# Another order of the four engines' call lists in the last stage of a fused four-layer kernel

### What does this kernel compute?

```python
def attn_layer(x, Wqkv, qs, ksc, Wo):          # x: (b, n, 128), 16 heads of 64
    q, k, v = split_heads(x @ Wqkv)
    q, k = l2norm(q) * qs, l2norm(k) * ksc
    q = q * cos * scale + rotate_half(q) * sin * scale
    k = k * cos / scale + rotate_half(k) * sin / scale
    sim = einsum(q, [previous window, own window] of k) * 8      # windows of 32
    attn = softmax(where(mask, -max, sim))
    return merge_heads(attn @ v2) @ Wo

def ffn_layer(x, g, bln, W1, b1, W2, b2):
    xn = (x - mean(x)) / sqrt(var(x) + 1e-5) * g + bln
    a, gate = split(xn @ W1 + b1)                                # 341 each
    return a * gelu(gate) @ W2 + b2

for i in range(6):
    x = attn_layer(shift_tokens(x), ...) + x
    x = ffn_layer(shift_tokens(x), ...) + x
```

### What does the change do?

Only the order of calls in the lists of TensorE, ScalarE, VectorE and GpSimd changes, and the offsets of the alignment directives with them. No operation, tile, wait or semaphore is added or taken away, though a call may move from the end of one pair's list to the head of the next (`length` of "k1", `sums` of "q0a", `total`). Between the first and the third Gelu, ScalarE's list had the square of a projection "q0a"; it now has the copy of "v1a". On VectorE, `total(2 * i, 1)` and `share(2 * i, 1)` now stand after `scale(2 * i, 0)`; on GpSimd, `sine` of "k0" of the next turn comes ahead of `cosine` of "q0". The core of the diff:

```diff
-        PLACE = {"q0a": (166, 46), "q0b": (45, 69), "k0a": (102, 89), "k0b": (122, 126), "v0a": (134, 160), "v0b": (169, 178),
-                 "q1a": (176, 185), "q1b": (65, 192), "k1a": (99, 208), "k1b": (106, 107), "v1a": (114, 115), "v1b": (35, 159)}
+        PLACE = {"q0a": (146, 38), "q0b": (25, 45), "k0a": (73, 65), "k0b": (93, 106), "v0a": (101, 114), "v0b": (149, 158),
+                 "q1a": (165, 165), "q1b": (45, 181), "k1a": (78, 188), "k1b": (86, 78), "v1a": (222, 95), "v1b": (23, 130)}
...
             project_out(2 * i + 1)
+            project(2 * i + 4, "k0a")
             turn_qk(2 * i + 3, 0, 3)
-            project(2 * i + 4, "k0a")
             centre(2 * i + 1)
+            project(2 * i + 4, "k0b")
+            project(2 * i + 4, "v0a")
+            variance(2 * i + 1)
             turn_qk(2 * i + 3, 1, 0)
-            project(2 * i + 4, "k0b")
-            variance(2 * i + 1)
-            project(2 * i + 4, "v0a")
             scores(2 * i + 3, 0)
             turn_qk(2 * i + 3, 1, 1)
             turn_p(2 * i + 2, 0)
...
+            values(2 * i + 2, 1)
             project(2 * i + 4, "v1a")
-            values(2 * i + 2, 1)
             ffn_gate(2 * i + 1, 0)
+            project_out(2 * i + 2)
             ffn_gate(2 * i + 1, 1)
-            project_out(2 * i + 2)
+            ffn_gate(2 * i + 1, 2)
+            ffn_up(2 * i + 1, 0)
             project(2 * i + 4, "v1b")
-            ffn_gate(2 * i + 1, 2)
-            project(2 * i + 5, "q0a")
-            ffn_up(2 * i + 1, 0)
             ffn_up(2 * i + 1, 1)
             ffn_up(2 * i + 1, 2)
-            centre(2 * i + 2)
+            project(2 * i + 5, "q0a")
             project(2 * i + 5, "q0b")
             turn_qk(2 * i + 4, 0, 0)
-            variance(2 * i + 2)
+            centre(2 * i + 2)
             project(2 * i + 5, "k0a")
             turn_qk(2 * i + 4, 0, 1)
+            variance(2 * i + 2)
...
         def act(i):
-            length(2 * i + 2, "k1")
             gelu(2 * i - 1, 0)
             gelu(2 * i - 1, 1)
+            value(2 * i + 2, "v1a")
+            gelu(2 * i - 1, 2)
             squared(2 * i + 3, "q0a")
-            gelu(2 * i - 1, 2)
             value(2 * i + 2, "v1b")
...
             exponent(2 * i + 3, 0)
-            squared(2 * i + 4, "k1a")
-            squared(2 * i + 4, "k1b")
-            value(2 * i + 4, "v1a")
             output(2 * i + 2, 1)
             exponent(2 * i + 3, 1)
+            squared(2 * i + 4, "k1b")
+            length(2 * i + 4, "k1")
...
         def dve(i):
-            sums(2 * i + 2, "q0a")
             sums(2 * i + 2, "q0b")
+            bounded(2 * i + 2, "q0")
+            total(2 * i, 0)
+            norm(2 * i + 2, "q0a")
             share(2 * i, 0)
-            bounded(2 * i + 2, "q0")
-            total(2 * i, 1)
-            norm(2 * i + 2, "q0a")
+            norm(2 * i + 2, "q0b")
             residual(2 * i - 1)
-            norm(2 * i + 2, "q0b")
             scale(2 * i, 0)
             sums(2 * i + 2, "k0a")
+            total(2 * i, 1)
+            share(2 * i, 1)
             sums(2 * i + 2, "k0b")
             bounded(2 * i + 2, "k0")
             normal(2 * i - 1)
-            share(2 * i, 1)
             norm(2 * i + 2, "k0a")
             norm(2 * i + 2, "k0b")
+            scale(2 * i, 1)
             hidden(2 * i + 1, 0)
-            scale(2 * i, 1)
...
         def pool(i):
             cosine(2 * i, "k1")
+            add(2 * i, "k1")
             sine(2 * i + 1, "q0")
-            add(2 * i, "k1")
...
             sine(2 * i + 2, "q0")
+            sine(2 * i + 2, "k0")
             cosine(2 * i + 2, "q0")
-            sine(2 * i + 2, "k0")
+            cosine(2 * i + 2, "k0")
             add(2 * i + 2, "q0")
-            cosine(2 * i + 2, "k0")
+            add(2 * i + 2, "k0")
             sine(2 * i + 2, "q1")
-            add(2 * i + 2, "k0")
```

More of the change, by code:

```diff
@@ L2758, in turn_back @@
                     mm.then_inc(z_turned.sem)
+            scores(2 * i + 2, 0)
             turn_qk(2 * i + 2, 1, 0)
-            scores(2 * i + 2, 0)
             project(2 * i + 3, "v0b")
             project(2 * i + 3, "q1a")
+            turn_qk(2 * i + 2, 1, 1)
             project(2 * i + 3, "q1b")
-            turn_qk(2 * i + 2, 1, 1)
             project(2 * i + 3, "k1a")
@@ L2768, in pe @@
             values(2 * i + 1, 0)
+            project(2 * i + 3, "k1b")
             turn_qk(2 * i + 2, 1, 3)
-            project(2 * i + 3, "k1b")
             project(2 * i + 3, "v1a")
+            scores(2 * i + 2, 1)
             turn_qk(2 * i + 3, 0, 0)
             turn_p(2 * i + 1, 1)
-            scores(2 * i + 2, 1)
+            project(2 * i + 3, "v1b")
             turn_qk(2 * i + 3, 0, 1)
-            project(2 * i + 3, "v1b")
             project(2 * i + 4, "q0a")
@@ L2792, in pe @@
             project(2 * i + 4, "v0b")
+            turn_qk(2 * i + 3, 1, 2)
             project(2 * i + 4, "q1a")
-            turn_qk(2 * i + 3, 1, 2)
             values(2 * i + 2, 0)
@@ L2798, in pe @@
             turn_p(2 * i + 2, 1)
+            project(2 * i + 4, "k1a")
             scores(2 * i + 3, 1)
-            project(2 * i + 4, "k1a")
             project(2 * i + 4, "k1b")
+            values(2 * i + 2, 1)
             project(2 * i + 4, "v1a")
-            values(2 * i + 2, 1)
             ffn_gate(2 * i + 1, 0)
+            project_out(2 * i + 2)
             ffn_gate(2 * i + 1, 1)
-            project_out(2 * i + 2)
+            ffn_gate(2 * i + 1, 2)
+            ffn_up(2 * i + 1, 0)
             project(2 * i + 4, "v1b")
-            ffn_gate(2 * i + 1, 2)
-            project(2 * i + 5, "q0a")
-            ffn_up(2 * i + 1, 0)
             ffn_up(2 * i + 1, 1)
             ffn_up(2 * i + 1, 2)
-            centre(2 * i + 2)
+            project(2 * i + 5, "q0a")
             project(2 * i + 5, "q0b")
             turn_qk(2 * i + 4, 0, 0)
-            variance(2 * i + 2)
+            centre(2 * i + 2)
             project(2 * i + 5, "k0a")
             turn_qk(2 * i + 4, 0, 1)
+            variance(2 * i + 2)
             turn_back(2 * i + 1, range(FINAL - 1))
@@ L2823, in pe @@
             project(2 * i + 5, "k0b")
+            project(2 * i + 5, "v0a")
+            turn_qk(2 * i + 4, 0, 3)
             turn_p(2 * i + 3, 0)
-            turn_qk(2 * i + 4, 0, 3)
-            project(2 * i + 5, "v0a")
         def act(i):
@@ L2942, in gelu @@
                     a.preload_act_table_set(EXP_LN)
-            length(2 * i + 2, "k1")
             gelu(2 * i - 1, 0)
             gelu(2 * i - 1, 1)
+            value(2 * i + 2, "v1a")
+            gelu(2 * i - 1, 2)
             squared(2 * i + 3, "q0a")
-            gelu(2 * i - 1, 2)
             value(2 * i + 2, "v1b")
-            centred(2 * i)
             squared(2 * i + 3, "q0b")
             turned(2 * i + 2, 0, 0)
+            centred(2 * i)
+            turned(2 * i + 2, 0, 1)
+            squared(2 * i + 3, "k0a")
             length(2 * i + 3, "q0")
-            squared(2 * i + 3, "k0a")
-            turned(2 * i + 2, 0, 1)
             root(2 * i)
@@ L2960, in act @@
             length(2 * i + 3, "k0")
+            value(2 * i + 3, "v0a")
             spread(2 * i + 1, 0)
-            value(2 * i + 3, "v0a")
             turned(2 * i + 2, 1, 0)
@@ L2965, in act @@
             squared(2 * i + 3, "q1a")
+            turned(2 * i + 2, 1, 1)
             squared(2 * i + 3, "q1b")
-            turned(2 * i + 2, 1, 1)
+            turned(2 * i + 2, 1, 2)
             length(2 * i + 3, "q1")
-            turned(2 * i + 2, 1, 2)
+            exponent(2 * i + 2, 0)
+            output(2 * i + 1, 0)
             squared(2 * i + 3, "k1a")
-            output(2 * i + 1, 0)
             turned(2 * i + 2, 1, 3)
             squared(2 * i + 3, "k1b")
-            exponent(2 * i + 2, 0)
+            length(2 * i + 3, "k1")
             turned(2 * i + 3, 0, 0)
-            length(2 * i + 3, "k1")
             spread(2 * i + 1, 1)
-            affine(2 * i)
+            squared(2 * i + 4, "q0a")
             value(2 * i + 3, "v1a")
             turned(2 * i + 3, 0, 1)
-            squared(2 * i + 4, "q0a")
             output(2 * i + 1, 1)
             squared(2 * i + 4, "q0b")
+            value(2 * i + 3, "v1b")
+            length(2 * i + 4, "q0")
             exponent(2 * i + 2, 1)
-            value(2 * i + 3, "v1b")
             turned(2 * i + 3, 0, 2)
-            length(2 * i + 4, "q0")
+            squared(2 * i + 4, "k0a")
+            affine(2 * i)
             turned(2 * i + 3, 0, 3)
-            squared(2 * i + 4, "k0a")
             centred(2 * i + 1)
-            turned(2 * i + 3, 1, 0)
             squared(2 * i + 4, "k0b")
             root(2 * i + 1)
+            turned(2 * i + 3, 1, 0)
             length(2 * i + 4, "k0")
+            affine(2 * i + 1)
             value(2 * i + 4, "v0a")
@@ L2997, in act @@
             spread(2 * i + 2, 0)
+            value(2 * i + 4, "v0b")
```

(43 more changed lines are left out.)

### What did one profiled run look like?

How to read it: one execution, slowest core, us unless ns; L and a number is a source line. 1 busy time by engine, 2 the same in 40 slices (tenths; PEclk the granted TensorE clock), 3 DMA queues, 4 the chain that set the end, 5 groups by cost and what they waited for, 6 DMA issues and landing times.

```text
span 4614.0 us, 141541 instructions
## 1 busy us (share of the span) xinstructions
PE 4353.3 (94%) x56640; PEld 2935.0 (64%) x56640; DVE 3712.9 (80%) x5128; ACT 3235.8 (70%) x6002; POOL 3650.9 (79%) x1951
## 2 busy tenths in 40 slices
PE   7889899978887999999999999999999999999998
PEld 4556688854443666666666666666666666666665
DVE  6874466659998788888888888888888888888885
ACT  4666656557775677777777777777777777777775
POOL 2223344459997999989999999999999899999993
PEclk9999999989999999999999999999999999999998
DMA  2000000013331222332323323332233322322222
GB/s 82 2 2 2 2 1 1 1 77 159 156 161 53 61 66 66 73 70 64 70 63 75 74 60 70 74 72 64 61 69 73 73 63 64 80 67 68 61 65 54
DMA packets 164390, 290.70 MB, mean 63 GB/s; under 512 B 44063, under 2 KB 61350, under 8 KB 159654
## 3 DMA queue, kind: packets, MB, share of 16 engines
q1 hardware_dynamic: 162310, 281.40, 23.4%
q10 hardware_dynamic: 1440, 0.24, 0.0%
HBM read 90.16 MB, written 2.62 MB: 20 GB/s over the span
## 4 chain that ended last, share of the span: by engine, by line
PE 56%; DVE 4%; issue 4%; DMA 2%; ACT 1%; POOL 1%; SPq 1%; DVEq 0%; ACTq 0%; POOLq 0%
PE ps L2629 18%; PE ps L2687 8%; PE ps L2699 7%; PE ps L2644 7%; PE ps L2660 5%; PE ps L2673 3%; PE ps L2725 3%; PE ps L2741 3%; PE ps L2732 3%; DMA L3f_vw<-L3f_v 2%; DVE L3f_ss L3024 1%; DVE L3f_raw L3041 1%; PE ps L2706 1%; PE ps L2712 1%; SPq L2475 0%
## 5 line engine op out<-in xcount | busy, mean ns | idle before, releaser
L3224 POOL TENSOR_TENSOR L3f_t<-L3f_raw,L3f_rot 128x1024 f32<-128x1024 f32 x384 | 1085.5, 2827 | 198.9 <-DVE L3f_raw L3041 194.2
L2629 PE MATMUL ps<-L3f_wqkv,all_z 128*128 128x512 f32 x2304 | 1146.9, 604 | 9.9 <-DVE L3f_raw L3041 8.9
L3241 POOL TENSOR_TENSOR L3f_raw<-L3f_raw,L3f_t 128x1024 f32<-128x1024 f32 x384 | 914.8, 2382 | 7.5
L3233 POOL TENSOR_TENSOR L3f_raw<-L3f_raw,L3f_rot 128x1024 f32<-128x1024 f32 x384 | 910.0, 2370 | 7.5
L2840 ACT ACTIVATE L3f_sqr<-ps 128x512 f32<-128x512 f32 x768 | 452.5, 596 | 267.4 <-PE ps L2629 264.4
L3041 DVE TENSOR_TENSOR L3f_raw<-ps,L3f_ri 128x512 f32<-128x512 f32 x768 | 498.6, 686 | 159.9 <-ACT L3f_ri L2850 151.2
L3024 DVE TENSOR_REDUCE L3f_ss<-L3f_sqr 128x8 f32<-128x512 f32 x768 | 515.0, 679 | 105.8 <-ACT L3f_sqr L2840 100.2
L2644 PEld LDWEIGHTS ps<-all_ident,L3f_raw 128*128 128x128 f32 x3072 | 362.8, 141 | 306.9 <-issue 271.8
L2629 PEld LDWEIGHTS ps<-L3f_wqkv,all_z 128*128 128x128 f32 x2304 | 393.4, 191 | 229.7 <-issue 176.3
L2644 PE MATMUL ps<-all_ident,L3f_raw 128*128 128x128 f32 x3072 | 473.5, 277 | 9.1 <-POOL L3f_raw L3241 3.9
L2687 PEld LDWEIGHTS ps<-L3f_pT,L3f_vw 128*64 128x64 f32 x12288 | 377.5, 139 | 101.1 <-issue 82.5
(11 more groups left out here) (332 smaller groups left out, 8623.9 us busy)
## 6 DMA issues: line engine op xcount, KB each, us to landing
L3f_vw<-L3f_v SPq DMA_DIRECT2D x1344, 128.0 KB, 2.4
L3a_Bs<-L3a_rows SPq DMA_DIRECT2D x16, 2048.0 KB, 7.2
L3a_Cs<-L3a_rows SPq DMA_DIRECT2D x16, 2048.0 KB, 11.7
L3f_vw<-L3f_v SPq DMA_DIRECT2D x192, 64.0 KB, 2.5
L3f_wqkv<-in_L_ffn_Wqkv SPq DMA_DIRECT2D x24, 256.0 KB, 3.8
L3f_wqkv<-in_L_ffn_Wqkv SPq DMA_DIRECT2D x6, 512.0 KB, 4.5
L3f_wo<-in_L_ffn_Wo SPq DMA_DIRECT2D x48, 64.0 KB, 2.3
out<-all_x SPq DMA_DIRECT2D x8, 256.0 KB, 3.1
```

The lines of the kernel that those rows point to most:

```text
L2629: p.matmul(PS[:, j % 3, :], Z[:, u % NSEQ, t * P:t * P + P], w, start=True, stop=True).then_inc(proj.sem)
L3224: g.tensor_tensor(t.rearrange("p h (b e) -> p h b e", b=2), r.rearrange("p h (b e) -> p h b e", b=2)[:, :, ::-1, :], w[:, 1, :].rearrange( ...
L3233: g.tensor_tensor(r, r, w[:, 0, :].unsqueeze(1).broadcast_to((P, H, HD)), ALU.mult).then_inc(cosined.sem)
L3241: g.tensor_tensor(r, r, t, ALU.add).then_inc(rotated.sem)
```

### How fast was the old version?

| | before |
|---|---|
| time, median of 3 runs | 4618.05 us (4612.4 to 4628.29) |
| profiled execution: its own time | 4615.32 us |
| profiled execution: span | 4614.0 us |
| mean granted clock of TensorE | 0.985 of full speed |
| PE busy | 4353.3 us (94%) |
| DVE busy | 3712.9 us (80%) |
| POOL busy | 3650.9 us (79%) |
| ACT busy | 3235.8 us (70%) |
| DMA, mean | 63 GB/s |

### What was predicted before the run?

The prediction took TensorE to bound the last stage, so that only waits could be won. 24 us won by the new order, less 6 us more wait for the product, gave 18 us: 4618 to 4600 us, range 4560 to 4655.

### Faster or slower?

Change in run time: +0.92%.

| | before | after |
|---|---|---|
| time, median | 4616.53 us (4612.4 to 4628.29, 4 runs) | 4663.26 us (4644.67 to 4672.61, 4 runs) |
| ratio to before, 95% interval | | 1.0092 (1.0066 to 1.0118) |
| span of the profiled execution | 4614.0 us | 4662.6 us |
| PE busy | 4353.3 us | 4358.4 us |
| POOL busy | 3650.9 us | 3603.0 us |

What follows compares the result with a forecast made beforehand.

Steps and rivals of the forecast that it cites:

- TensorE bounds the stage, and only waits can be won or lost: Last stage: TensorE busy 393.55 of 400 us; only its idle rows, about 50 us, and small late starts can be won.
- TensorE's wait for the layer norm's product, ahead of the turning of the probabilities, grows by 6 us on balance: Turning of the probabilities: the 0.48 us wait, some 16 us in 48 pairs, was counted to cost 6 us more.
- The count: VectorE before the product: total and share added, one normalization and q0a's sums taken out, 6 us more.
- 24 us are won by the rest of the order: Third Gelu, feed-forward matmuls and earlier projections: an estimated 0.5 us a pair, 24 us won.
- The strongest way to the other side: VectorE behind the residual: product wait grows about 0.8 us in 48 pairs, 4655 us; slower by over 0.3%: chance 0.33.

### Why was the prediction wrong?

The prediction was 4600 us, a small gain, with a range of 4560 to 4655 us; the kernel took 4663.26 us.

**The main cause.** The change makes VectorE late for TensorE. In an ordinary pair VectorE's residual is released by TensorE's output projection, so the stretch behind the residual starts at a time that TensorE sets, and TensorE then waits for three of VectorE's results in it: the layer norm's product, k0a's normalization and q1a's. The new list moved a total of 1.2 us from ahead of the residual to behind it and took a normalization of 0.7 us out. In another place, the sum of q0a moved ahead of the scores' maximum and stands 1.6 us idle there for its square. The exponent of ScalarE's list moved behind the length of q0, which waits for VectorE.

What shows it: the changed kernel with VectorE's whole old list, and on ScalarE the exponent ahead of the length again, took 4626.09 us, 1.0005 (0.9993 to 1.0017) of the time before, with the lists of TensorE and GpSimd, the rest of ScalarE's and the offsets as changed. With VectorE's old list alone it took 4642.48 us; with the exponent's place alone put back it became slower, 4681.14 us. By the ratios to the kernel before, VectorE's list takes back 0.54 of the 0.92%, and the exponent's place beside it another 0.33. The new VectorE list alone in the old kernel took 4768.03 us, and the total alone moved there, 4666.41 us.

The loss of 48.6 us in the traces has two main parts: 13.8 us in 35 ordinary pairs, where TensorE waits for the product, and 19.4 us in the five pairs in which VectorE also makes the next layer's rotation tables. In the second part the longer waits of TensorE are only 9.3 us: right behind each of them its granted clock fell to 1.2 GHz, where before it stayed at 2.4.

**Point by point.**

- *TensorE bounds the stage, and only waits can be won or lost.* Right as far as the work goes: its busy time changed by 5 us in the whole program, the time by 47 us. But a wait can cost more than its length. In the five pairs in which VectorE also makes rotation tables TensorE's mean granted clock was 0.95 to 0.98 after waits of 3.5 us, and 1.00 before, after waits of 2.0 to 2.1 us: an estimate of 11 to 12 us from these clocks, which no term of the sum had. With VectorE's old list and the exponent's old place the waits in these pairs were 1.9 to 2.0 us; three of the five lost clock all the same (mean 0.97 to 0.98) and took 66.9 to 67.0 us, the two that kept 1.00 took 65.3 and 65.4 us.
- *TensorE's wait for the layer norm's product, ahead of the turning of the probabilities, grows by 6 us on balance.* Wrong in size, and this is the step that fails first: it grew from 15.4 to 34.3 us, so by 19 us. The count took off the sum of q0a, which left the pair's head. But in an ordinary pair what is ahead of the residual didn't shorten this wait, because VectorE is there in time and the output projection releases the residual: before, VectorE stood 0.3 us idle there in 31 of the 35. Behind the residual, the balance is a total and a share (1.45 us) against one normalization (0.69 us): 0.76 us. In line with that, the wait grew from about 0.46 us to 1.2 us on average (27.8 us in the 23 long ordinary pairs, none in the 12 short ones).
- *24 us are won by the rest of the order.* Wrong, and the larger miss. It was taken as half of TensorE's idle time in the steady stretch, without a wait that the change would remove; in the 35 ordinary pairs before, the trace lists 13.2 us of waits for the product and 1.6 us of others, and the rest of the idle time is gaps of under 0.15 us. With VectorE's old list and the exponent's old place, the rest of the new order took 4626.09 us beside 4623.32 us before: nothing won. In the changed kernel 12 of the 35 ordinary pairs won 0.8 us each (63.0 instead of 63.8 us), about 10 us, and 23 lost 1.0 us each (64.8 us). Which kind a pair is goes with the scaling: 1.22 us in every short pair, 2.6 to 3.5 us in every long one.
- *The strongest way to the other side: the wait for the product grows by 0.8 us in each of 48 pairs, 4655 us.* The mechanism is real and its size per wait was close, but that 4655 us is near the measured 4663.26 us is partly luck. It had 38 us from this wait; the wait grew by 19 us, the ordinary pairs lost 13.8 us, and most of the rest came from pairs and a clock that this way did not have.
- *Not in the prediction at all: the five pairs with rotation tables.* They lost 19.4 us of the 48.6 us by which the profiled executions differ. VectorE has 4.8 us of extra work there (3.9 to 4.0 us before), and the idle time ahead of the sum of q0a had used up its slack. Starting from the kernel in which the total and the share stand behind the normalizations, moving that one sum behind the scores' subtraction took these pairs from 69.8 to 70.9 us down to 66.2 us and the kernel from 4680.2 to 4657.62 us. A steady pair doesn't show this; it has to be looked for where the extra work falls.
- *The alignment directives' offsets* were not taken up. The new ones fit the new list: with the old ones in the changed kernel it took 5265.86 us.

**How the wait misled.** With the total and the share behind the product, TensorE's wait for the product went from 34.3 to 2.4 us, and the kernel took 4659.95 us: a wait for k0a's normalization had taken its place. With both behind the normalizations it took 4680.2 us, and TensorE waited 40.3 us in all for normalizations, nearly all of it for a later one. The row named the first result that came late, and not the work that made it late.

**What stays open.** The pairs with a new Wo (6.8 us more), the last two pairs (5.1 us) and the stretch up to the first full pair (3.9 us) were not tested apart. With VectorE's old list and the exponent's old place the Wo pairs were still 8.5 us longer than before while the ordinary ones were 3.6 us shorter, so some of this lies with the other lists. Why the same list of VectorE costs 145 us among the old lists and 47 us among the new ones was not taken apart. In the changed kernel the short scalings start 0.03 to 0.08 us ahead of GpSimd's operation and most long ones with it or behind it; what decides it where the rows start under 0.05 us apart is open: in two neighbouring pairs the scaling's row started 0.03 us ahead each time and was short once and long once. How many pairs fall on either side may also be part of why four runs of the changed kernel spread over 28 us; only one of them has a trace, so that is not shown.

### What carries over to other kernels?

When calls of one in-order engine are reordered beside a bound engine, find the call that the bound engine releases, and add up the work between it and each result that the bound engine waits for. What stands ahead of it is free only while the engine is back in time for it: with VectorE's old list and ScalarE's new one it was not, and TensorE waited 0.5 us for the residual in the ordinary pairs. Look at several waits on the same engine together, since removing the first shows the second. And look at the odd pairs with extra work as well as the steady one: they show first when an engine's slack has gone. Read TensorE's granted clock beside its waits there: in the pairs with rotation tables it cost more than the longer waits did.

### What did the runs show of the hardware?

- TensorE's granted clock was 0.50 of full speed (1.2 GHz) for the 6 us behind a 3.5 us wait, and four projection matmuls took 3.62 us there instead of 1.88. It fell behind the waits of 3.5 us in all five pairs in which VectorE also makes rotation tables. It stayed at 1.00 in the ordinary pairs, with waits of up to 1.5 us. Behind waits of about 2 us it fell in three of five such pairs in one kernel, which cost 1.6 us each (67.0 against 65.4 us), and in none of five in the kernel before.
- VectorE's scaling of 128x1024 with both operands in SBUF took 1.22 us where it started 0.03 to 0.08 us ahead of a GpSimd operation, which then took 3.4 us instead of 2.4, and up to 3.48 us where the GpSimd operation's row started ahead of it or within 0.05 us. VectorE's reductions (one input) kept 0.67 and 1.21 us beside GpSimd. The Trainium skill, "SBUF — State Buffer", section "Who interferes with whom", says that a VectorE instruction with two SBUF inputs contends with a GpSimd instruction that reads SBUF, and that issue order decides who blocks. Both agree with this trace, the second in all 12 short pairs and 19 of 23 long ones; in the other four the scaling's row started 0.01 to 0.05 us ahead and it was blocked all the same, so rows that close don't tell who was first.
- With alignment offsets that don't fit the instruction list TensorE stood 449 us on issue (234.5 + 124.0 + 90.3 us) and the kernel took 5265.86 us instead of 4663.26, though all of the arithmetic was the same and only no-operations and their places differed. Its mean granted clock was 0.958 and not 0.982, so the clock is part of the loss. The Trainium skill, "Runtime: NRT & Kernel Launch", section "Instruction fetch mechanics", has the stream refilled in blocks of 256 instructions and the cost of crossing a boundary mostly hidden. In this kernel it is hidden only where the offsets fit: 1.9 us of such waits in the changed kernel with its own offsets. That the lost time is instruction fetch is an inference from the block of 256; no run measured it apart.
